# Matmuls of a zero tile while TensorE waits, in a two-layer decoder on eight cores

### What does this kernel compute?

```python
x = _layernorm(x + _L0_attn_ref(x, ...))    # causal attention over axis 0 (16 positions), 32 heads of 128, 8 KV groups
x = _layernorm(x + _L0_xattn_ref(x, ctx, ctx, ...))  # 16 heads, context of 64 rows, interference mixing
x = _layernorm(x + _L0_ffn_ref(x, ...))     # base matmul + 8 low-rank experts, sparsemax router
x = _layernorm(x + _L1_attn_ref(x, ...))    # causal attention over 64 positions with RoPE, 32 heads, 8 KV groups
x = _layernorm(x + _L1_xattn_ref(x, ctx, ctx, ...))  # 32 heads of 16, context of 64 rows
x = _layernorm(x + _L1_ffn_ref(x, ...))     # shared expert + 16 routed experts, top 2, silu
return x

def _layernorm(x, axis=-1, eps=1e-05):
    m = jnp.mean(x, axis=axis, keepdims=True)
    v = jnp.var(x, axis=axis, keepdims=True)
    return (x - m) / jnp.sqrt(v + eps)
```

### What does the change do?

`Core` gets a 128x128 float32 tile `still`, which VectorE sets to zero at the very start, and a helper `busy(pe, b, n)` that issues `n` matmuls of that tile with itself into the first 128 columns of PSUM bank `b`. `busy` is called with 16 matmuls at the start of TensorE's program, ahead of the wait for the first transfer; with 12 ahead of the first `turn_probs` of each cross-attention; with 12 and 4 around the first `turn_qk` of the second self-attention; and with 11 ahead of `turn` and 3 ahead of `ready` of four norms. The bank named in each call holds nothing that is still read. No other instruction is changed or moved.

```diff
+        self.still = sb("still", [P, P])
+        self.still_set = self.sem("still_set")
...
+    def busy(self, pe, b, n):
+
+        for _ in range(n):
+            pe.matmul(self.bank[:, b, 0:P], self.still[:], self.still[:], start=True, stop=True, skip_group_check=True)
...
+        pe.wait_ge(core.still_set, 1)
+        core.busy(pe, 7, 16)
         pe.wait_ge(self.xq_loaded, 16)
         query(0)
...
     def vector_queries(self, dve):
         nc, bank, stream = self.nc, self.core.bank, self.core.stream
+        nc.vector.memset(self.core.still[:], 0.0).then_inc(self.core.still_set, 1)
...
         for w in range(self.W):
             if w + 3 < self.W:
                 scores(w + 3)
+            if w == 0:
+                core.busy(pe, 5, 12)
             turn_probs(w)
...
         project(0)
+        core.busy(pe, 5, 12)
         turn_qk(0)
+        core.busy(pe, 5, 4)
         pe.wait_ge(self.mask_rounded, 1)
...
                 cross0.tensor(pe)
+                core.busy(pe, 0, 11)
                 norm_x0.turn(pe)
+                core.busy(pe, 0, 3)
                 norm_x0.ready(pe)
                 ffn0.tensor(pe)
+                core.busy(pe, 4, 11)
                 norm_f0.turn(pe)
+                core.busy(pe, 4, 3)
                 norm_f0.ready(pe)
                 attn1.tensor(pe, cross1)
+                core.busy(pe, 2, 11)
                 norm_a1.turn(pe)
+                core.busy(pe, 2, 3)
                 norm_a1.ready(pe)
                 cross1.tensor(pe)
+                core.busy(pe, 0, 11)
                 norm_x1.turn(pe)
+                core.busy(pe, 0, 3)
                 norm_x1.ready(pe)
                 ffn1.tensor(pe)
```

### What does the profiler show before the change?

The page is one execution under the profiler, slowest core; times in us unless marked ns, Lnnn a source line. Parts: engine busy times, 40 slices in busy tenths (PEclk is TensorE's granted clock), DMA queues, the critical chain, the costliest instruction groups (busy, mean ns, idle before and its releaser), DMA issues.

```text
span 427.6 us, 4872 instructions; the slowest of 8 cores (418.6 to 427.6 us)
## 1 busy us (share of the span) xinstructions
PE 381.9 (89%) x1896; PEld 245.1 (57%) x1896; DVE 164.0 (38%) x338; ACT 129.9 (30%) x232; POOL 44.9 (10%) x43
## 2 busy tenths in 40 slices
PE   5999999999999996997669899999958759799994
PEld 5899989775666654674235565556524346344441
DVE  0343434767544527833423223323212180552222
ACT  1333321455443435450201233322312532311120
POOL 1000001000000110421001222122220120100000
PEclk9999999999999999898987999999999688699998
DMA  8999892032576697002532486666994620468600
GB/s 207 321 330 346 274 335 74 2 115 83 147 215 191 210 299 236 0 2 98 199 103 75 150 245 242 237 204 188 211 304 157 253 89 2 147 218 297 223 0 25
DMA packets 24101, 75.38 MB, mean 176 GB/s; under 512 B 4352, under 2 KB 5248, under 8 KB 23824
## 3 DMA queue, kind: packets, MB, share of 16 engines
q1 hardware_dynamic: 24080, 75.09, 54.9%
HBM read 74.81 MB, written 0.26 MB: 176 GB/s over the span
## 4 chain that ended last, share of the span: by engine, by line
PE 80%; DMA 7%; DVE 6%; ACT 2%; SPq 2%; issue 2%; POOL 1%; DVEq 0%; ACTq 0%
PE banks L151 26%; DMA w_raw<-in_weights_dram 7%; PE banks L399 6%; PE banks L333 5%; PE banks L1087 4%; PE banks L385 4%; PE banks L1283 4%; PE banks L351 3%; PE banks L46 3%; PE banks L45 3%; PE banks L47 3%; PE banks L746 3%; PE banks L734 2%; PE banks L725 2%; PE banks L1064 1%
## 5 line engine op out<-in xcount | busy, mean ns | idle before, releaser
L151 PE MATMUL banks<-w_raw,xT 128*128 128x512 f32 (+2 forms) x240 | 98.3, 569 | 2.3 <-ACT xT L226 1.7
L151 PEld LDWEIGHTS banks<-w_raw,xT 128*128 128x128 f32 x240 | 48.9, 213 | 46.5 <-issue 41.2
L333 PE MATMUL banks<-xT,w_raw 128*128 128x128 f32 x256 | 33.3, 292 | 5.6 <-DMA w_raw<-in_weights_dram 5.6
L333 PEld LDWEIGHTS banks<-xT,w_raw 128*128 128x128 f32 x256 | 32.6, 207 | 6.5 <-issue 4.4
L1087 PE MATMUL banks<-w_raw,l1a_oT 128*128 128x512 f32 x64 | 29.8, 592 | 0.0
L399 PE MATMUL banks<-l0a_u,w_raw 128*128 128x512 f32 x64 | 28.6, 592 | 0.0
L106 DVE TENSOR_TENSOR w_lo<-w_raw,w_hi 128x1024 fp32r<-128x1024 f32 x20 | 24.4, 1225 | 10.4 <-ACT w_hi L101 9.7
L101 ACT CAST w_hi<-w_raw 128x1024 fp32r<-128x1024 f32 x20 | 20.9, 1049 | 7.8 <-PE banks L47 7.8
L1188 DVE TENSOR_REDUCE l1a_top<-banks 128x4 f32<-128x512 f32 x8 | 5.5, 692 | 38.8 <-PE banks L1064 38.8
L399 PEld LDWEIGHTS banks<-l0a_u,w_raw 128*128 128x128 f32 x64 | 12.1, 189 | 12.9 <-issue 12.5
L534 DVE TENSOR_TENSOR l0a_qT_lo<-banks,l0a_qT_hi 128x512 fp32r<-128x512 f32 x8 | 5.5, 692 | 36.3 <-ACT l0a_qT_hi L483 36.3
(11 more groups left out here) (196 smaller groups left out, 553.6 us busy)
## 6 DMA issues: line engine op xcount, KB each, us to landing
w_raw<-in_weights_dram SPq DMA_DIRECT2D x126, 512.0 KB, 7.0
f_b<-in_f_b_dram SPq DMA_DIRECT2D x2, 1152.0 KB, 12.8
l0a_xkT<-in_xkT_dram SPq DMA_DIRECT2D x4, 512.0 KB, 16.3
w_raw<-in_weights_dram SPq DMA_DIRECT2D x7, 256.0 KB, 6.3
x_bo<-in_x_bo_dram SPq DMA_DIRECT2D x2, 256.0 KB, 9.1
xT<-in_xqT_dram SPq DMA_DIRECT2D x1, 256.0 KB, 2.6
x<-in_x_rows_dram SPq DMA_DIRECT2D x1, 256.0 KB, 16.2
ctx_raw<-in_ctxT_dram SPq DMA_DIRECT2D x1, 256.0 KB, 14.6
```

The costliest lines, as they stand in the source:

```text
L151: mm = pe.matmul(out, x[:, k, :], self.stream.columns(blocks[k // per_block], col, col + n), start=start and k == 0, stop=stop and k == KC ...
L333: mm = pe.matmul(bank[:, g % 2, h * P:(h + 1) * P], stream.columns(n, col, col + HD), core.xT[:, k, :], start=k == 0 and h == 0, stop=k == ...
```

### What were the times without the change?

| | before |
|---|---|
| median time of 3 runs | 426.5 us |
| time of the profiled execution | 429.57 us |
| span of the profile, slowest core (core 6) | 427.6 us |
| spans of the 8 cores | 418.6 to 427.6 us |
| mean granted TensorE clock, by core | 0.940 to 0.960 |
| TensorE busy (matmul) | 381.9 us (89%) |
| VectorE busy | 164.0 us (38%) |
| ScalarE busy | 129.9 us (30%) |
| share of the chain that ended last: TensorE, DMA, VectorE | 80%, 7%, 6% |

### What happened to the run time?

Change in run time: -3.3%.

With the zero matmuls the kernel takes 411.94 and 412.57 us, against 425.74 to 427.32 us before: the ratio is 0.9665, with a 95% interval of 0.960 to 0.973, so 3.35% or 14.3 us faster. The median of all five runs, 419.96 us, also holds three (419.96 to 434.75 us) in which the clock of one die, or of single cores on both, was lower than the rest's, and the five runs before hold one such (485.66 us); the ratio leaves all four out.

What follows compares the result with a forecast made beforehand. It took a serial chain as the bound: TensorE idles for VectorE's norm, then works at a lower granted clock. 426.5 - 8.0 (priced falls) - 5.5 (unpriced places) + 2.0 (falls that stay) = 415 us, range 408 to 424 us.

Steps and rivals of the forecast that it cites:

- The falls and their price: Behind three norms and the first rotated queries: restored clock gives back 1.7, 1.9, 2.4 and 2.0 us, together 8.0 us.
- 5.5 us for what I did not price: Norm ahead of the first feed-forward, two softmaxes and the windows' tails: may add 5.5 us of gain, not priced by rows.
- The price of a zero matmul: At full clock, 0.11 us each, as a transpose of that shape; eleven fill 1.2 us, three 0.33 us.
- That 1.3 us may stay idle: In the norms' 2.56 us waits: about 1.3 us stays idle, less than the 233 us stretch stood without a fall.
- a stretch at 233 us: Stretch whose TensorE idles 2 us in shorter pauses yet kept clock 1.00; taken as evidence that 1.3 us idle is safe.
- the 2 us that I took off for falls that stay: Some clock falls probably stay despite the zero matmuls, adding 2.0 us back to the forecast time.
- The start gains nothing: Start of the kernel: zero matmuls there gain nothing, because the first weights' transfers end last.
- The other side, 432 us: Clock falls anyway, zero matmuls cost 0.285 us: 0.8 us lost in each of four norms, some 2 us in softmaxes.

### Why was the prediction right?

The forecast was 415 us with 408 to 424 us, and the kernel takes 412.3 us. The main cause of the measured gain is the granted clock of TensorE in the work behind its waits: with the waits filled by zero matmuls it stays at 1.00 (2.4 GHz) where it had fallen to half (1.2 GHz), on the slowest core of the trace a mean of 0.994 against 0.948, and a projection of eight records behind the fourth norm takes 3.67 us where it took 6.17 us. The norms' waits did not become shorter: the first transposes still start 2.56 us after the stage's last matmul. What shows that filling the wait is the cause is the run with the norms' zero matmuls issued ahead of the last projection of each stage instead: equally many of them, the waits idle again, the clock at 0.50 behind the second and third norm, and 438.3 us. Of its 18.6 us over the changed kernel (median spans) 12.5 us are the zero matmuls themselves, now on the path, and 6.1 us are the falls that came back.

Point by point (six norms, counted from the start; the second to the fifth have the zero matmuls):

- **The falls and their price.** I took four stretches behind waits, each worth its length times what the clock lacked, 8.0 us together. The mechanism held, and in all four the clock is 1.00 now. In the cores' median the parts between norms give back 1.7 us (second to third), 4.8 (third to fourth, with the fall behind the first rotated queries in it), 3.6 (fourth to fifth) and 2.8 us (fifth to end), 12.9 us, against 13.5 us that I had as 8.0 plus 5.5 us for what I did not price. The total was near, but its two halves were not: where I priced 3.6 us (behind the third norm and the rotated queries), 2.4 (behind the fourth norm) and 2.0 us (behind the fifth), the parts of the way that hold these stretches gave 4.8, 3.6 and 2.8 us, with the second softmax in the 3.6. The 5.5 us without rows were a guess, and it was luck that it came near what was missing.
- **The price of a zero matmul.** This step was wrong. I took 0.11 us, from four transposes in 0.44 us. The trace after shows a float32 matmul of the same shape as two records of about 0.12 us, so it costs 0.24 us; a transpose of a float32 tile is one record and no measure for it. Eleven then fill 2.62 us, the whole wait and not half.
- **That 1.3 us may stay idle.** I argued that half of the wait left open brings no fall, because a stretch at 233 us with 2 us of idle time in it kept its clock at 1.00. That compared one pause with a sum of shorter ones (1.20 and 0.78 us), and the change did not test it, since its zero matmuls fill the wait. Tested by itself, the step holds for some cores only. With 5 and 1 zero matmuls in place of 11 and 3, so that 1.45 and 0.34 us stay idle, the clock held behind the second norm on seven of eight cores, and fell behind the third and right behind the fourth on five of eight and behind the fifth on seven; the one run that can be compared took 415.9 us. So half filling keeps about 11 of the 14 us (one run, no interval), and the rest came by luck, because the matmuls are twice as long as I thought. For the 2 us that I took off for falls that stay, the traces have one: 8 to 9 us behind the fourth norm, in the scores ahead of the first softmax, where pauses of 0.77 and 1.40 us stay open, three of eight cores still fall and lose 1.2 to 1.3 us (32 score records in 5.36 us on core 6, in 3.67 us on core 0).
- **The start gains nothing.** Right, and it may cost a little: the 16 zero matmuls run from 1.05 us to between 6.3 and 7.8 us and hold back the first projections, which had begun at 4.3 to 5.8 us. The first norm is reached at 154.5 us in the changed kernel's trace against 153.3 before, but at 153.6 us in three other traces with the same start, so most of that 1.2 us is not the zero matmuls. In all of these traces, on every core, TensorE waits once more for weights, by 0.5 to 3.0 us, ahead of work that starts between 13.4 and 16.2 us.
- **The other side, 432 us**, needed the clock to fall although the waits are filled. It did not at the four norms: the three matmuls behind the transposes take 0.83 us with their tail, and the projection starts 0.56 us after the last transpose, as before. Its price of 0.285 us for a zero matmul at the lower clock was no price either: it came from four transposes of a norm in 1.14 us, which take 0.89 us at full clock, as TensorE turns the two halves of `x` one after the other.
- **What I did not see.** The time is that of the slowest core, and falls differ by core: from the first norm to the second, cores took 42.9 to 45.1 us before and 42.9 or 43.0 us after. In the runs that are compared the slowest span lies 3.0 us above the median one before (424.2 and 421.2 us, means of seven runs) and 2.0 us after (410.2 and 408.2, two runs). So about 13 of the 14 us are what the middle core gains and 1 us is less spread. The weights' wait of 4.0 us on core 6, gone after, is an event of single cores: none of the other cores waited over 0.32 us there before, and a core of the run with the zero matmuls moved ahead waited 3.2 us. With it the profiled spans of the slowest cores differ by 17.7 us where the median times of the compared runs differ by 14.3.

On the clock the Trainium skill, page "TensorE: Matmul & The Clock Gate", section "HAM oscillation — how this bites in real kernels", describes this pattern: TensorE waits between bursts, its clock drops, and each burst starts at the lower clock. The traces here agree, at 0.50 to 0.66 behind waits of 2.56 us. The same page's section "Why this matters for your kernels" sets the limit for such pauses above the 2.56 us of the norms; by that, with each pause taken alone, neither the 2.56 us before nor the 1.45 us of the half-filled norms would have brought a fall. The traces differ from it: behind the norms' 2.56 us the mean clock was 0.50 to 0.66 over stretches of 4 to 5 us, and behind 1.45 us it was 0.57 over 4 us on one core.

The parts of the change measured alone: the norms' zero matmuls without the others gave a ratio of 0.9765 (10.0 us less than before), the others without the norms' 0.9875 (5.3 us less). Which of the others (first softmaxes, rotated queries, start) gives how much was not run by itself. The median core of the run with the norms alone is 3.2 us behind that of the whole change: it loses 1.0 us between the first norm and the second, 2.7 between the third and the fourth, where the rotated queries are, and 0.9 between the fourth and the fifth, and reaches the first norm 1.3 us sooner.

What stays open: why the clock fell on some cores and not on others at equal idle time, how much lies in each of the places but the norms, and whether zero matmuls of fewer columns would do.

### What carries over to other kernels?

Where TensorE waits for a chain of small steps on another engine, read the granted clock and the mean of one record behind the wait, not only the wait: here 2.56 us of idle time cost another 1.7 to 2.8 us in the work that followed. Useless matmuls in the wait are free as long as they end before it does, so size them by the record time of the very form that is issued (float32: two records, 0.24 us for 128 columns), and fill the wait nearly whole. The same number of matmuls just ahead of the wait was pure cost: 3.1 us for 14 of them, and nearly all of the falls came all the same.

### What did the runs show of the hardware?

- The clock fell to half after pauses as short as 1.45 and 0.34 us, with 0.89 us of transposes and one zero matmul between them, on some cores and stages and not on others. Even 2.56 and 0.56 us did not bring it down every time: with the zero matmuls moved ahead, core 6 took 14.99 us from the second norm to the third, which is 11.86 us plus the 3.13 us of zero matmuls and no fall, and the others 16.4 to 18.1 us.
- The moment of the fall differs by core at the same wait. In the kernel before, ahead of the transposes behind the second norm, core 6 still had a clock of 1.00 (four transposes in 0.89 us) and fell only with the projection (0.64 from 198 to 202 us); core 0 had fallen by the end of the wait (0.97 from 197 to 198 us, 0.50 from 198 us on) and took 1.14 us for the same four.
- Matmuls of a tile of zeros are enough to keep the clock up: with 28 records of them in 3.45 us at each of the four norms, the stretches of 5 us right behind the third, fourth and fifth norm were at 1.00 on all eight cores, and the projection behind the second took the same 5.40 us. Whether real data would do better was not tried.
- A stretch without falls repeats to 0.01 us on eight cores: 11.86 us from the second norm to the third on every core after (11.87 on one). Such a constant makes a fall on a single core visible without a clock reading.
